# A graph network on one core: the column before the maximum scan, and the way of the middle stage's rows into the accumulator

**Profiler page.** One profiled execution on the slowest core, in us unless ns is written; L12 is line 12 of the kernel. 1 busy time (PEld: TensorE's weight loads), 2 busy tenths in 40 slices (PEclk: granted clock), 3 DMA queues, 4 the chain that ended last, 5 costly groups with the idle time before them and its releaser, 6 DMA issues.

```text
span 1682.8 us, 57793 instructions
## 1 busy us (share of the span) xinstructions
PE 1070.0 (64%) x16277; PEld 867.2 (52%) x16277; DVE 1268.8 (75%) x3956; ACT 898.5 (53%) x2771; POOL 1198.5 (71%) x1249
## 2 busy tenths in 40 slices
PE   4658777777877788755521444554444568967775
PEld 2446666666666687654421444554444558842211
DVE  5468999999999999899962455555455559949998
ACT  1676766667666523388853233333333323348885
POOL 5766777777776057777777777777777746768886
PEclk9777987878888899999975666667666679979998
DMA  2244555555555343367743444444444434324453
GB/s 58 46 107 114 131 129 123 125 119 126 126 126 124 102 112 94 92 219 259 253 168 84 102 103 103 105 105 105 110 106 102 112 97 106 101 68 147 154 156 124
DMA packets 277278, 203.83 MB, mean 121 GB/s; under 512 B 93712, under 2 KB 245732, under 8 KB 277190
## 3 DMA queue, kind: packets, MB, share of 16 engines
q1 hardware_dynamic: 236398, 166.08, 34.4%
q0 software_dynamic: 25280, 25.74, 8.5%
q10 hardware_dynamic: 15512, 10.94, 2.4%
HBM read 124.53 MB, written 77.73 MB: 120 GB/s over the span
## 4 chain that ended last, share of the span: by engine, by line
DVE 27%; POOL 27%; issue 23%; PE 8%; ACT 5%; DVEq 4%; DMA 3%; POOLq 1%; ACTq 1%; SPq 1%
POOL work L575 22%; POOL acc L312 5%; DVE work L990 3%; DVE work L1112 3%; DVE work L1068 3%; PE bank L1195 3%; DVEq L307 2%; PE bank L1236 2%; DVE onehot L934 2%; DVE work L1001 2%; DVE work L1117 2%; DVE work L1073 2%; DVE work L1127 2%; DVE bank L991 2%; DVE work L982 2%
## 5 line engine op out<-in xcount | busy, mean ns | idle before, releaser
L1195 PE MATMUL bank<-steprow,onehot 128*128 128x65 bf16 (+1 forms) x14208 | 585.9, 207 | 317.3 <-DVE onehot L934 293.1
L1195 PEld LDWEIGHTS bank<-steprow,onehot 128*128 128x128 bf16 x14208 | 558.1, 107 | 344.7 <-DVE acc L312 187.5
L575 POOL DMA_INDIRECT work<-hs_dram,idx_now x392 | 380.1, 970 | 123.7 <-issue 119.2
L525 POOL DMA_INDIRECT work<-in_x,idx_now x360 | 354.6, 985 | 129.3 <-issue 111.4
L762 ACT ACTIVATE work<-work,ewe 128x64 f32<-128x64 f32 x392 | 98.9, 335 | 310.4 <-DMA work<-hs_dram,idx_now 310.4
L312 POOL TENSOR_TENSOR acc<-acc,work 128x260 f32 (+1 forms) x208 | 168.5, 810 | 133.1 <-issue 86.7
L934 DVE TENSOR_SCALAR onehot<-node_of,rel 128x512 bf16<-128x512 bf16 x768 | 251.0, 368 | 0.0
L962 DVE TENSOR_TENSOR work<-work 128x520 f32<-128x520 f32 x98 | 67.4, 688 | 223.0 <-ACT work L638 223.0
L312 DVE TENSOR_TENSOR acc<-acc,bank 128x260 f32 (+1 forms) x384 | 160.4, 418 | 57.8 <-issue 48.5
L955 DVE TENSOR_SCALAR onehot<-node_of,rel 128x512 bf16<-128x512 bf16 x416 | 200.1, 558 | 2.0 <-PE bank L1195 1.5
L701 ACT ACTIVATE work<-bank 128x260 f32<-128x260 f32 (+1 forms) x208 | 77.8, 385 | 158.5 <-PE bank L1195 109.8
(11 more groups left out here) (211 smaller groups left out, 1956.2 us busy)
## 6 DMA issues: line engine op xcount, KB each, us to landing
steprow<-rows_dram SPq DMA_DIRECT2D x488, 97.5 KB, 2.0
rows_dram<-work SPq DMA_DIRECT2D x98, 390.0 KB
x_dram<-work SPq DMA_DIRECT2D x49, 256.0 KB, 2.9
hs_dram<-work SPq DMA_DIRECT2D x49, 256.0 KB, 3.1
work<-x_dram SPq DMA_DIRECT2D x49, 256.0 KB, 2.9
work<-in_ef SPq DMA_DIRECT2D x97, 128.0 KB
work<-in_x SPq DMA_DIRECT2D x48, 256.0 KB, 2.9
out<-work SPq DMA_DIRECT2D x48, 256.0 KB, 3.0
```

The source lines that it names most:

```text
L525: nc.gpsimd.indirect_dma_start(g1[u][:, o:o + D], None, x[:, :], bass.IndirectOffsetOnAxis(ap=table[:, n0 + n:n0 + n + 1], axis=0)).then_i ...
L575: nc.gpsimd.indirect_dma_start(g3[u][:, n * D:(n + 1) * D], None, hs_d[:, :], bass.IndirectOffsetOnAxis(ap=idx_now[u][:, n:n + 1], axis=0) ...
L1195: last = T.matmul(u[:, q, 0:cols], onehot[:, n, t, q * P:(q + 1) * P], steprow[:, 4 * v + n, t, part, 0:cols], start=(t == 0 and part == 0 ...
```

**Timings so far.**

| | before |
|---|---|
| time, median of 3 runs | 1678.97 us (1677.72 to 1679.8) |
| the profiled execution: its time, its span | 1684.56 us, 1682.8 us |
| busy: TensorE, VectorE, ScalarE, GpSimd | 1070.0, 1268.8, 898.5, 1198.5 us |
| first stage, stretch 200 to 300 us: VectorE, ScalarE busy | 94.10, 68.44 us |
| middle stage, stretch 740 to 860 us: VectorE, ScalarE, GpSimd busy | 114.26, 105.80, 94.12 us |

**Task.**

```python
m = x[src] + edge_attr                      # layer 0: softmax over the edges of a node
ex = exp(m - segment_max(m, dst)[dst])
a = ex / max(segment_sum(ex, dst)[dst], 1e-38)
out0 = relu(segment_sum(m * a, dst) @ W0.T + b0) + x
x1 = layernorm(x + out0)
...
h = x1 @ W1.T                               # layer 1: a normalised graph convolution
out1 = segment_sum(h[src] * norm[:, None], dst) + h * dinv**2 + bias   # self loops
x2 = layernorm(x1 + where(out1 > 0, out1, prelu_w * out1))
```

**Change tried.** The maximum scan takes its first value directly from the last column of the other buffer. The column that TensorE reads is copied by ScalarE, and TensorE waits for that copy. In the middle stage ScalarE writes its scaled rows directly into the accumulator; VectorE's copy and the four buffers fall away, and the store to memory reads the accumulator, where the 64 numbers of a node stand 65 apart.

```diff
-        hso = [*hst, *[t[:, 0:8 * D] for t in rows3_w]]
...
             def store_h(b, u, i):
                 sp.wait_ge(S["hs_out"], b + 1)
-                sp.dma_start(own_view(hs_d, b), hso[u].rearrange("p (n f) -> p n f", f=D)).then_inc(s_hsst[u], 16)
+                sp.dma_start(own_view(hs_d, b), accn[:, bass.ds(BATCH * b, BATCH), 0:D]).then_inc(s_hsst[u], 16)
...
                 nc.scalar.activation(m_s[u], m_p[u][:, :], ACT.Copy).then_inc(S["m_ready"], 1)
+                if not first(c, 1):
+                    act.wait_ge(S["max_ready"], c)
+                if not first(c):
+                    act.wait_ge(S["z_ready"], c - 1)
+                nc.scalar.activation(run_max[u][:, 0:1], run_max[1 - u][:, COLS:], ACT.Copy).then_inc(S["colmax"], 1)
...
-                if not first(b, 4):
-                    act.wait_ge(s_hsst[u], 16 * i)
-                    act.wait_ge(S["hs_acc"], b - 3)
+                act.wait_ge(S["z"], b + 1)
+                held(act)
                 for n in range(BATCH):
-                    last = nc.scalar.activation(hso[u][:, n * D:(n + 1) * D], h_p[u % 2][:, n * D:(n + 1) * D], ACT.Copy,
+                    last = nc.scalar.activation(at(accn, BATCH * b + n)[:, :, 0:D], h_p[u % 2][:, n * D:(n + 1) * D].unsqueeze(1), ACT.Copy,
                                                 scale=hdv[u][:, n:n + 1])
...
-                V.tensor_copy(run_max[u][:, 0:1], run_max[1 - u][:, COLS:]).then_inc(S["colmax"], 1)
-                dve.wait_ge(S["colmax"], c + 1)
-                V.tensor_tensor_scan(run_max[u][:, 1:], n_p[:, :], m_s[u], run_max[u][:, 0:1], ALU.add, ALU.max).then_inc(S["max_ready"], 1)
+                if not first(c, 1):
+                    dve.wait_ge(S["colmax"], c)
+                V.tensor_tensor_scan(run_max[u][:, 1:], n_p[:, :], m_s[u], run_max[1 - u][:, COLS:], ALU.add, ALU.max).then_inc(S["max_ready"], 1)
...
-            def keep_h(b, u, i):
-
-                dve.wait_ge(S["hs_out"], b + 1)
-                V.tensor_copy(nodes(b), hso[u].rearrange("p (n f) -> p n f", f=D)).then_inc(S["hs_acc"], 1)
-            staged(dve, (1, node_statistics, 4), (0, relu_x, 4), (5, keep_h, 4))
+            staged(dve, (1, node_statistics, 4), (0, relu_x, 4))
 
 
-            dve.wait_ge(S["hs_acc"], CHUNKS)
+            dve.wait_ge(S["hs_out"], CHUNKS)
...
                 pe.wait_ge(S["max_ready"], c + 1)
+                pe.wait_ge(S["colmax"], c + 1)
...
-            pe.wait_ge(S["hs_acc"], CHUNKS)
+            pe.wait_ge(S["hs_out"], CHUNKS)
```

**Estimate beforehand.** The prediction took VectorE's chain of waits to bound the first stage and, after the change, DMA the middle stage: 1679 - 8 + 2 = 1673 us, with 1659 to 1694 us in 8 of 10 cases.

**After the run.** Run time went down by 0.77%.

The kernel takes 1665.88 us (median of 5 runs, 1660.98 to 1669.4) against 1678.97 us before: a ratio of 0.9923, 95% interval 0.9901 to 0.9945, so 0.8% faster.

What follows compares the result with a forecast made beforehand.

Steps and rivals of the forecast that it cites:

- its two terms: First stage: 8 us saved by moving the one-column copy off VectorE; middle stage: 2 us lost to a DMA wait.
- Taking the one-column copy's 0.16 us from each of 49 turns, 8 us in all: First stage: VectorE starts the maximum scan 0.16 us earlier in each of 49 turns, worth 8 us.
- The condition that every turn keeps the gain: First stage: 8 us needs every turn to keep 0.16 us; some wait on a TensorE-ScalarE loop, which also holds the copy.
- ScalarE's copy of the column is done in time: First stage: ScalarE copies the column during the 1.29 us maximum scan, so TensorE should find it done.
- VectorE's gain in the middle stage becomes a wait on the DMA, +2 us: Middle stage: 256 B store pieces at 21 ns hold a batch at about 3.1 us, +2 us over 49 batches.
- The slow rival, 1692 us: Middle stage: pieces at 30 ns make a batch 3.5 us, adding some 21 us; slower outcomes overall had chance 0.29.
- ScalarE does not follow, so that a batch can't come down to VectorE's 2.65 us: Middle stage: VectorE could reach about 2.65 us a batch, but ScalarE stays busy 2.7 us and keeps some waits.

**Why the time was right and one of its two terms wrong.**

**The main cause of the 13 us is the first stage: VectorE's turn got shorter.** A turn is VectorE's round of operations for one chunk of edges, from one scan of the weighted sums to the next. Where TensorE's granted clock stayed at its upper level (2.4 GHz) over the whole turn, a turn fell from 10.32 to 10.01 us, and from 10.31 to 10.00 us when extra matmuls kept TensorE busy in both kernels. The new maximum scan alone, with the old middle stage, took 1664.98 us against 1675.84 us (ratio 0.9933, 0.9912 to 0.9954), nearly all of the gain; its 48 turns took 503.4 us and those of the whole change 504.0, against 515.4 before. The new middle stage alone took 1669.68 us (0.9937 to 0.9978), so that the times alone don't part the two halves; the traces do, with 11.4 us for the first stage and some 3 for the middle one.

**Taking the one-column copy's 0.16 us from each of 49 turns, 8 us in all:** right in mechanism, somewhat small in size. The trace shows 0.19 us up to the operation behind the maximum scan. Another 0.13 us a turn came out of the eight builds of one-hot matrices behind it, 2.70 us before and 2.57 after on the mean of the turns with the clock up. What lengthened them before was not tested. The condition that every turn keeps the gain, those that wait on TensorE and ScalarE included, did not hold: four of the first eight turns take 12.0 us in both kernels, and all eight together lost only 0.6 us, while the 40 behind them lost 0.27 us each. The stage gained 11.4 us in the pair of profiles. Two traces with the old scan have it at 515.4 and 510.8 us, four with the new scan at 501.1 to 504.0 (none with added matmuls), so 7 to 14 us is what the traces bear.

**ScalarE's copy of the column is done in time:** right. It takes 0.19 us behind ScalarE's copy of the matrix, at 319.09 us of a turn whose maximum scan starts at 323.29, long before TensorE needs it.

**TensorE's clock** was not in the prediction. It falls in both kernels, costs 0.24 us a turn before and 0.28 after, and so explains none of the gain, although its mean between 200 and 500 us rose from 0.84 to 0.92. A higher mean clock was no proof of a cause: of 40 turns compared in each kernel the clock was down for a part of 30 before and of 13 after, yet 12 took 10.7 us or more before, and 12 after.

**VectorE's gain in the middle stage becomes a wait on the DMA, +2 us:** this is the step that failed. The store of a batch of nodes now goes in pieces of 256 B instead of 2 KB, and the step was that the 16 DMA engines can't do that in time. The size was nearly right: by share of the queue a batch took 0.939 x 70 x 16 / 23.7 = 44 us of engine time, summed over the 16 engines, instead of 38, where 47 had been forecast; a 256 B piece lasts 18 ns on the mean in the trace between 760 and 830 us, where 21 had been taken from the gathers. The conclusion was not: that queues don't reach full occupancy, so that a batch would take 3.1 us. No row of the kernel before gave such a limit; the engines ran at 94 to 96%, a batch took 2.96 us, and no wait of VectorE ended with a transfer. The proof is the run that stored whole 2 KB pieces and left out the copy: occupancy 79%, and the batch 2.97 us, no shorter than the 2.96 of the change. The slow rival, 1692 us, falls with it: it set 30 ns a piece, which no row gave and no run shows. The stage gained 4.2 us (146.1 to 146.6 us in three traces with the copy, 141.5 to 142.0 in four with the rows written directly) and gave 1.0 back where the last store lands, so the term is -3 instead of +2 us. The Trainium skill ("DMA: Bandwidth & Descriptors", Why small descriptors are slow (HBM only)) has a fixed overhead for each small piece; the trace agrees, 18 ns for a piece of 256 B against 84 for one of 2 KB, 10.5 ns for the same bytes.

**ScalarE does not follow, so that a batch can't come down to VectorE's 2.65 us:** the limit was right, its reason not. VectorE is busy 2.61 us a batch now, but a batch takes 2.96. Taking one eighth of ScalarE's scaling away (7 us less work in 110) left it at 2.96. What holds it is VectorE's own order: the copy into the accumulator stood between the relu and the statistics that read it, and filled the wait between them. With it the statistics started 0.26 us after the relu's end, and without it they still start 0.19 after it, so that of the copy's 0.41 us only 0.07 came out in its place; with a relu that is 0.07 us shorter and 0.05 lost elsewhere a batch gained 0.09 us (146.1 - 141.9 = 4.2 us over 48 batches). That VectorE's instructions and its own waits fill the whole stretch is shown by the traces of three kernels (97.06 + 13.0 of 110 us in the change); that another operation in that place would cost as little as the copy did is argued, not run.

The total came out inside the range, 1665.9 for 1673, with both terms on the slow side: 8 for about 10, +2 for -3. That is no support for the middle stage's term: the range, 1659 to 1694 us, was wide enough to hold a term of the wrong sign.

**What to carry to other kernels.**

An operation taken off the busiest engine is worth its time only if the next operation can start in its place: look at what stood on both sides of it, and whether the one behind reads the one ahead. A queue at 95% is not yet a limit: ask whether any engine's wait ends with one of its transfers. And where an execution mixes turns at two clocks, compare turns of the same clock, not means.

**What the runs showed of the hardware that was not expected.**

- In the middle stage the 16 DMA engines held 94 to 96% occupancy over 70 us and more, with a third of the bytes in 256 B pieces, and no engine waited for them; a store of 256 KB landed 3.6 us after its issue instead of 3.1.
- Five added matmuls a turn, by zeros, made the kernel before faster (ratio 0.9972, 0.9949 to 0.9995): keeping TensorE busy in a wait took 9 of 12 turns of 10.7 us or more away.
- In the kernel after, TensorE was idle for 3.21 us up to 324.61 us and the clock stayed up; with the added matmuls it fell in a turn (at 246 us) whose idle stretch was 2.26 us. What tells such turns apart is open.
- VectorE's relu takes 0.69 to 1.14 us for the same shape in the middle stage, in neighbouring batches. Its length goes with GpSimd's work: in the kernel after, the 10 relus of 0.69 us (of 42 batches) overlap GpSimd's elementwise operations by 0.14 us or less, and the 18 of 1.05 to 1.14 by 0.61 to 0.76; before, where most overlap by 0.43 to 0.53, they take 0.96 to 1.01. Times alone show this; no run moved GpSimd's operations.
